# Delta rule: sums of squares issued chunk by chunk among the T products, alpha projection ahead of them, third state update ahead of the norms

## What was changed

The sums of squares of q and k (square_sums, 32 calls) no longer stand ahead of t_step(2): they are issued inside it, four calls ahead of each chunk's two T products, and the alpha projection project_gate(0) moves ahead of both. The sums of squares of y (head_sums, 16 calls) are issued inside t_step(4) in place of after it, four calls ahead of every second chunk, and the two waits of head_sums now stand ahead of all of level 4's T products. On VectorE the third state update, state(2), stands ahead of norms. The number of products is the same.

```diff
--- before.py
+++ after.py
@@ -2754,8 +2754,20 @@
                 if l > 1:
                     pe.wait_ge(tt_ready, 1)
                     pe.sem_clear(tt_ready)
+                if l == 2:
+                    pe.wait_ge(sq_ready, 1)
+                    pe.sem_clear(sq_ready)
+                if l == 4:
+                    pe.wait_ge(kq_pe, 1)
+                    pe.sem_clear(kq_pe)
+                    pe.wait_ge(y_ready, 1)
+                    pe.sem_clear(y_ready)
                 left = (TT0, TT, TT, TT, TTH)[l - 1]
                 for u in range(NC):
+                    if l == 2:
+                        sums_by_head(sq[:, u // TB, :], u, u % TB, ss_ps if u + 1 == NC else None)
+                    if l == 4 and u % 2 == 0:
+                        sums_by_head(ysq, u // 2, u // 2, sy_ps if u + 2 == NC else None)
                     for h in range(2):
                         r = pe.matmul(even(c.psum[half(h), T_, chunk(u)], 1 << l), left[half(h), chunk(u)], Z[half(h), u, :],
                                       start=False, stop=False, skip_group_check=True)
@@ -2882,15 +2894,6 @@
                         r = pe.matmul(c.psum[half(h), Q_, chunk(u)], hs[:, chunk(u)], W[:, 4 * P + h * DH:4 * P + (h + 1) * DH],
                                       start=True, stop=True)
                 r.then_inc(v_ps, 1)
-
-            def head_sums():
-
-                pe.wait_ge(kq_pe, 1)
-                pe.sem_clear(kq_pe)
-                pe.wait_ge(y_ready, 1)
-                pe.sem_clear(y_ready)
-                for t in range(TB):
-                    sums_by_head(ysq, t, t, sy_ps if t + 1 == TB else None)
 
             def output():
 
@@ -2954,9 +2957,9 @@
                 project_k()
                 from_state(2)
                 z_and_gram(2)
-                square_sums()
+                pe.wait_ge(sq_ready, 1)
+                project_gate(0)
                 t_step(2)
-                project_gate(0)
                 solve(2)
                 z_and_gram(3)
                 state_and_output(2)
@@ -2969,7 +2972,6 @@
                 state_and_output(3)
                 project_v()
                 t_step(4)
-                head_sums()
                 z_and_gram(5)
                 output()
                 t_step(5)
@@ -3254,8 +3256,8 @@
                 sums_in()
                 transposed(2)
                 z_copy()
+                state(2)
                 norms()
-                state(2)
                 masked(4, gr_fwd)()
                 residual(3)
                 key_scales(0)
```

## The computation

```python
q = q / (jnp.linalg.norm(q, axis=-1, keepdims=True) + EPS)
k = k / (jnp.linalg.norm(k, axis=-1, keepdims=True) + EPS)
alpha = jax.nn.sigmoid(h @ alpha_w + alpha_b).reshape(bsz, seq, H, DK)
beta = jax.nn.sigmoid(h @ beta_w + beta_b)
def step(s, inp):
    qt, kt, vt, at, bt = inp
    s = s * at[..., None]
    u = jnp.einsum('bhd,bhdv->bhv', kt, s)
    s = s + bt[..., None, None] * (kt[..., None] * (vt - u)[..., None, :])
    out = jnp.einsum('bhdv,bhd->bhv', s, qt)
    return (s, out)
...
y = y * jax.lax.rsqrt(jnp.mean(y * y, axis=-1, keepdims=True) + EPS) * head_norm_w
```

## Where the time went without the edit

| | |
|---|---|
| median of 3 runs | 5159.2 us |
| lowest of 3 | 5153.82 us |
| profiled execution, its own time | 5168.82 us |
| its span | 5166.7 us |
| TensorE busy | 3930.6 us (76%) |
| VectorE busy | 2952.1 us (57%) |
| GpSimd busy | 2636.9 us (51%) |
| ScalarE busy | 1773.3 us (34%) |

### Its profile

How to read it: one execution, slowest core, us unless ns; L and a number is a source line. 1 busy time by engine, 2 the same in 40 slices (tenths; PEclk the granted TensorE clock), 3 DMA queues, 4 the chain that set the end, 5 groups by cost and what they waited for, 6 DMA issues and landing times. The chain is left out here.

```text
span 5166.7 us, 181702 instructions
## 1 busy us (share of the span) xinstructions
PE 3930.6 (76%) x73332; PEld 3140.3 (61%) x73332; DVE 2952.1 (57%) x8172; ACT 1773.3 (34%) x4061; POOL 2636.9 (51%) x3000
## 2 busy tenths in 40 slices
PE   4779973674068888888888888888886679588695
PEld 2534443564047676777767676766764479477595
DVE  5832267755556565566556566555655655488723
ACT  3732231442023333333333333333333134211163
POOL 2310017514546666666666666666664252477644
PEclk8989986886579999999999999999998889799797
DMA  0030003664000000000000000000000056200154
GB/s 22 2 137 0 0 3 99 183 183 120 24 15 13 11 13 11 11 13 11 14 11 13 11 13 11 13 11 11 13 11 11 18 196 236 90 1 1 61 187 124
DMA packets 129703, 249.33 MB, mean 48 GB/s; under 512 B 24672, under 2 KB 60656, under 8 KB 127344
## 3 DMA queue, kind: packets, MB, share of 16 engines
q1 hardware_dynamic: 98224, 178.93, 10.9%
q0 software_dynamic: 16384, 33.59, 2.2%
q10 hardware_dynamic: 14400, 26.22, 1.4%
HBM read 178.89 MB, written 59.77 MB: 46 GB/s over the span
## 5 line engine op out<-in xcount | busy, mean ns | idle before, releaser
L2597 POOL TENSOR_TENSOR e_kd<-e_kd,e_tail 128x512 f32<-128x512 f32 x325 | 369.3, 1136 | 602.5 <-PE psum L2709 601.9
L2739 PE MATMUL psum<-e_T,e_N 64*64 64x32 f32 x10400 | 406.1, 229 | 70.1 <-remote 35.0
L2739 PEld LDWEIGHTS psum<-e_T,e_N 64*64 64x64 f32 x10400 | 367.4, 142 | 99.4 <-issue 98.4
L2709 PE MATMUL psum<-e_kd,e_k 64*64 64x64 f32 x10400 | 399.9, 230 | 29.4 <-DVE e_AT L3127 28.5
L729 POOL DMA_INDIRECT m_back<-m_rows_out,m_idx x256 | 254.4, 994 | 300.3 <-DVEq L1169 126.0
L2709 PEld LDWEIGHTS psum<-e_kd,e_k 64*64 64x64 f32 x10400 | 365.2, 144 | 37.4 <-issue 37.4
L3133 DVE COPY e_Z<-psum 64x256 f32<-64x256 f32 x325 | 135.8, 418 | 398.0 <-PE psum L2739 395.3
L3022 ACT ACTIVATE e_T<-psum 128x256 f32<-128x256 f32 x325 | 125.9, 387 | 637.3 <-PE psum L2760 637.3
L723 POOL DMA_INDIRECT rows_in<-xn,m_idx x256 | 258.5, 1010 | 145.1 <-issue 75.9
L2760 PE MATMUL psum<-e_Z,e_TT 64*64 64x32 f32 x8320 | 300.0, 222 | 29.3 <-DVE e_Z L3133 21.8
L840 PE MATMUL psum<-m_rowsT,m_w 128*128 128x128 f32 x2304 | 319.4, 298 | 3.0 <-DVE m_h L1145 2.3
(11 more groups left out here) (464 smaller groups left out, 10750.5 us busy)
## 6 DMA issues: line engine op xcount, KB each, us to landing
m_w<-in_m_w SPq DMA_DIRECT2D x88, 516.0 KB, 6.0
m_w<-in_m_w SPq DMA_DIRECT2D x224, 129.0 KB, 2.3
m_rows<-rows_in SPq DMA_DIRECT2D x100, 256.0 KB, 3.5
m_rows_out<-m_out ACTq DMA_DIRECT2D x100, 256.0 KB, 2.3
m_w<-in_m_w SPq DMA_DIRECT2D x88, 259.0 KB, 3.7
e_w<-in_e_w SPq DMA_DIRECT2D x66, 321.0 KB, 3.0
rows_in<-xn SPq DMA_DIRECT2D x6, 2048.0 KB, 23.8
m_wd<-in_m_wd SPq DMA_DIRECT2D x3, 2048.0 KB, 7.8
```

Of the source, the lines that this page charges most:

```text
L2597: return g.tensor_tensor(both_odd(dst[:], m), both_odd(src[:], m), gate.unsqueeze(1).broadcast_to((P, 2, nb, m)), ALU.mult)
L2709: r = pe.matmul(c.psum[half(h), G_, chunk(u)], keys[half(h), chunk(u)], both_odd(gated[half(h), :, chunk(u)], 1 << l), start=True, stop=True)
L2739: r = pe.matmul(c.psum[half(1 - h), Z_, u * HC:(u + 1) * HC], N[half(h), l - 1, chunk(u)], even(T[half(h), chunk(u)], 1 << l), start=True, ...
```

## On the chip

Change in run time: +1.7%.

The changed kernel takes 5244.95 us (median) against 5157.71 us for the kernel before in the same rounds: a ratio of 1.0172, 95% interval 1.0151 to 1.0192. It is slower by 1.7%, or 1.3 us in each of the 65 steps. The profiled execution took 5269.58 us, its span is 5267.6 us.

What follows compares the result with a forecast made beforehand. TensorE was taken to bound the 65 steps, with short waits; the state's saved 0.99 us is given back and level 4 adds 1.3 us a step, 65 x 1.3 = 85 us, giving 5240 us, range 5165 to 5280.

Steps and rivals of the forecast that it cites:

- Interleaving hides nothing: Sums mixed among T products on TensorE overlap nothing: together still about 2.0 us at level 2, 1.55 us at level 4.
- The third state no longer waits behind the norms and saves 0.99 us: On TensorE, from_state(3) loses its 0.99 us wait because the third state's update stands ahead of the norms.
- The later roots give that back in full: Roots end about 2 us later, delaying norms, residual(3) and solve(3); z_and_gram(4) starts about 0.5 us late, cancelling the saved wait.
- z_and_gram(5) starts 1.3 us late: After level 4 on TensorE, later T products and a delayed copy of T start z_and_gram(5) about 1.3 us late.
- The delay of the copy of T by the sums: At level 4, the sums among the T products hold back the copy of T by another 0.5 us.
- The start of level 4: Level 4's T products wait for the normed keys and y, starting near 2828.6 instead of 2827.69.
- Nothing behind it gives that back: No later work in the step recovers z_and_gram(5)'s delay, so each of 65 steps pays 1.3 us, 85 us in all.

Runs made afterwards that it cites:

- run 64: Not a follow-up run: the words are a verb and a count, Z and Gram products run 64 instructions in 1.16 us.

## Review

### Why the prediction was right, and which of its steps were off

The forecast was 5240 us, 1.6% slower, and 5245 us was measured, 1.7% slower. The direction, the places and the time were right. Two terms were mis-sized, in opposite directions, so the closeness of the total is in part luck: z_and_gram(5) was forecast 1.3 us late, and came 1.9 us late in the steps at full clock (below, "full steps": those in which the granted clock never fell) and 0.9 us late over all steps. Both are means over 62 steps of the two profiles, counted from the end of ScalarE's copy of the raw keys.

- **Main cause.** Beside the other two changes, the loss is level 4's. With level 4 left as it was, and level 2 and the state changed, the kernel took 5158.4 us, 1.0007 of the time before (0.9994 to 1.0019); with level 4 changed as well it is 1.0172. TensorE reaches the T products of level 4 before VectorE has the negated keys, and it now waits for them ahead of the products and not behind. And the sums among the products hold back the last product, on which the copy of T and the next level wait. With the waits moved and the sums left behind the products the ratio was 1.0105, so the waits are about 1.0% and the interleaving about 0.7%. The parts do not add up: level 2's change alone made the kernel 2.1% slower and level 4's alone 2.4%, and the state's move with level 4's change but without level 2's was not run.
- **"Interleaving hides nothing": right within 0.1 us.** At full clock it took 2.21 us from the first sum of level 2 to ScalarE's copy of T with the two mixed, and 2.28 us with the sums first. At level 4 the mix hid nothing: 1.37 us from the start of the first product to the start of the last in either order. The T products use two of the four quarters of the array, and half of the sums need the same two, so those quarters have the same work in either order; that this is the reason was argued from the code and not tested by itself. The Trainium skill, page "TensorEngine Tiling (Array Packing)", section "Key Properties", says that different tiles can load weights and multiply in parallel; the trace agrees where the tiles differ: Z and Gram products, which use opposite quarters, run 64 instructions in 1.16 us, little longer than the 1.05 us of 32 T products alone.
- **"The third state no longer waits behind the norms and saves 0.99 us": right.** Moved alone it made the kernel 1.2% faster, 5093.9 us, and 0.99 us in each of 65 steps would be 1.25%. This part of the change is the good one.
- **"The later roots give that back in full": right.** The roots start 1.8 us later at full clock (2.0 us in a step where the clock fell ahead of them), the norms, residual(3) and solve(3) behind them, and z_and_gram(4) 0.4 us later (0.5 was forecast). Level 2 with the state gives 1.0007. With level 2 changed and the state left behind the norms, the wait for the third state grew to 2.3 us and the kernel took 1.0211.
- **"z_and_gram(5) starts 1.3 us late": mis-sized at full clock.** There it was 1.9 us (15.84 us after the raw keys before, 17.75 us now), and the shortest full step grew from 35.0 to 37.2 us. The delay of the copy of T by the sums was near the forecast 0.5 us: from the first product of level 4 to z_and_gram(5) it is 2.48 in place of 2.01 us. The start of level 4 was the term that missed: 0.9 us late was forecast and 1.4 us measured at full clock. What was left out is a collision: the operation on VectorE that forms the negated keys took 0.69 us before and 1.38 us here, because GpSimd now scales keys and queries at that moment; both read SBUF. GpSimd's scaling of the keys grew from 0.62 to 1.07 us under it. The later roots alone do not bring it about; it takes the state's move, which sets VectorE ahead of GpSimd's list: with the state moved alone the operation took 1.09 us in the median, at no cost, as no T product waited for it; with level 2 changed alone, the roots as late as here, it took 0.69 us in all 66 instances. With seven small GpSimd operations left out of the changed kernel, so that the two no longer meet, the operation took 0.69 us in all 66 instances, the wait ahead of level 4 fell from 1.14 to 0.16 us, and the ratio from 1.0172 to 1.0089, so the collision cost 0.8% at most. The Trainium skill, page "SBUF — State Buffer", section "SBUF: two separate sides", says that a VectorE instruction with two SBUF inputs and a GpSimd instruction that reads SBUF exclude each other for a whole instruction. The trace agrees: in one step the negated keys, issued at 2847.59, end 0.54 us after GpSimd's operation does at 2848.43, near their own 0.69 us; and the multiplication ahead of them, which has one operand in PSUM, keeps its 0.65 us beside GpSimd.
- **"Nothing behind it gives that back", 65 times the same price: right behind it, wrong ahead of it.** From z_and_gram(5) to the next raw keys a full step takes 19.65 in place of 19.86 us, and the mean step 20.85 in place of 20.24. But z_and_gram(5) itself is 1.9 us late only at full clock; over all 62 steps it is 0.9 us late (17.15 before, 18.02 now). In all of these kernels the granted clock falls from 2.4 to 1.2 GHz for short stretches in many steps, in 41 of 62 before and 40 after. In the kernel before, 169 of its 218 us at the lower level lie 2 to 8 us after the copy of the raw keys, where solve(3) is still ahead and TensorE does not wait for it: solve(3) starts 8.94 us after the keys in full steps and 10.30 us on average. In the changed kernel solve(3) waits for the residual behind the late norms, 1.46 us at full clock and 1.04 us on average, and the time lost to the clock falls into that wait: it starts at 9.84 and 9.95 us. The kernel with level 4 as before, which lost no time, shows the same: z_and_gram(5) came 0.4 us late in its full steps and 0.3 us early on average. Behind z_and_gram(5) the changed kernel has 2.44 us a step at the lower level in place of 0.55, and that part is 0.6 us longer. Together 0.9 + 0.6 = 1.5 us in the profiled execution, 1.3 us in the medians, as the forecast had it. Why the clock falls where it does was not tested.
- The named releaser misled once: in that same step the profile puts the 1.14 us ahead of level 4 down to the squares of y, which ended at 2848.29, but the wait ended at 2849.30, 0.33 us behind the negated keys (2848.97). It fell away when those were made shorter.

### What to carry to other kernels

Mixing small products among others gained 0.07 us at most here, where half of them use the parts of the array that the others use, and it costs if the last product of the mix is what the next stage waits for: put work without a reader ahead of the wait, not among the products that feed it. A wait that comes forward together with such work must be priced by the time at which its slowest producer ends, after every delay that the same change causes upstream. Part a change into its pieces, and run them in pairs too: here one line was worth -1.2%, one piece +2.1% alone and 0.8 points less beside that line, and with the third the net loss came. Before two steps of two kernels are compared, look whether the clock fell in one of them; and compare the mean step as well, as a wait can take up what the clock costs.

### What the runs showed of the hardware

- One VectorE operation of 128x512 with both inputs in SBUF took 0.69 us by itself and up to 1.38 us with a GpSimd operation across it (median 1.30 us of 66); that one took 1.07 in place of 0.62 us.
- The granted clock fell to 1.2 GHz for 218 of some 2320 us in the kernel before, with TensorE 80 to 90% busy. What such a stretch costs hangs on the wait behind it: in a step of the changed kernel, where TensorE waited for VectorE behind it, z_and_gram(5) came some 0.15 us later than at full clock; the kernel before lost 1.4 us on average ahead of solve(3), where TensorE did not wait.
- The change at level 4 alone cost 1.0 us in the shortest step at full clock and 1.6 us on average. Of 62 steps, 21 were free of the lower clock before and three were with it; the mean granted clock over 1800 us went from 0.95 to 0.93. What set this off is open: TensorE had a new wait of 0.95 us ahead of level 5, but the changed kernel has nearly the same wait (0.90 us) and 22 free steps.
